# A two-layer graph network on one core: the order of small steps between TensorE's blocks

## The chip, the cores and the metric

The kernel runs on one core of a Trainium2 chip. The metric is the device time of one execution in microseconds. Five engines have their own instruction streams and wait for one another by semaphores: TensorE (PE in the rows, its weight loads PEld), VectorE (DVE), ScalarE (ACT), GpSimd (POOL) and SyncE (SP), which here issues every DMA.

## The reference

```python
h = jnp.maximum(_layernorm(x, axis=-1), 0.0)
x = x + _L0_gnn_ref(h, adj, ...)     # 12-head attention inside each graph, masked and biased by adj
h = jnp.maximum(_layernorm(x, axis=-1), 0.0)
x = x + _L1_gnn_ref(h, adj, ...)     # two layers of the one below
...
u = jnp.einsum('bid,bjd->bij', h, h) / temper
a = jax.nn.softmax(u, axis=-1)
delta = a * adjacency_matrix
attn = delta / (jnp.sum(delta, axis=-1, keepdims=True) + 1e-10)
hl = h @ wl.T + b_l
hs = h @ ws.T + b_s
hr = h @ wr.T + b_r
ctx = (attn * upper) @ hl + diag_a[..., None] * hs + (attn * lower) @ hr
o = (ctx - mean) / jnp.sqrt(var + LN_EPS) * g + beta
return (jax.nn.relu(o), None)
```

`x` is 128 graphs of 64 nodes with 384 features, float32.

## The kernel before

A unit is four graphs, 256 nodes, as two tiles of 128 rows (t = 0, 1); there are 32 units. Every float32 matmul operand is split into a float16 high half and the float16 remainder (`_hi`, `_lo`), and each product is made of three float16 matmuls. The high half comes from ScalarE and the low half from GpSimd or VectorE, by subtraction.

The work is a software pipeline over iterations i, written out by hand: on each engine `body(i)` lists the steps of several units in a fixed order. Unit u0 = i passes the attention layer ("QK", "V", "S", "O" on TensorE). Unit uE = i - 1 passes the first graph layer, called E: its weights times `hT_E` ("DE"), then the context ("CE"). Unit uF = i - 2 passes the second, F: transposes of the normalized `c_E` on TensorE ("TF"), "DF", "CF". Unit uO = i - 3 gets its output. `x_ln`, the input of unit i + 2, is normalized and split into `h_nat` in the same iteration. Iterations -2 to 3 and 30 to 34 are written out, 4 to 29 are a hardware loop of the same body. The letters U and A are the similarity of E and F together and the flip (transposition) of their attention matrices.

An iteration on TensorE before the change: QK, V block 0, TF, V block 1, DE blocks 0 and 1, S, U, DE 2, six DF blocks, DE 3, A, O, DE 4, DE 5, CF, CE. The eight PSUM banks are shared by a table (`BANKS`); `wait_bank` finds from the order in `FILLS` which reader a block has to wait for.

Two chains join the end of one iteration to the front of the next. For layer F: CE, then on VectorE the sum `c_E` (`add_same`), its statistics and their aggregate `mv_E`, on GpSimd `inverse_root` (`ve_E`, `neg_mean_E`, `rstd_E`, `shift_E`), on ScalarE `norm_apply`, and then TF. For layer E: GpSimd adds the attention result to `x_res`, VectorE makes its statistics, GpSimd its root, ScalarE `z_nat` and `z1` (`relu_split`), GpSimd subtracts them (`first_layer_lo`, one step for each tile), and SP turns `z_nat` into `hT_E` with one DMA transpose; then DE can start. SP works its DMA list in order too.

In `iterations`:

```python
            for i in SPECIAL_FIRST:
                body(i)
            with eng.Fori(*LOOP) as i:
                body(i)
            for i in SPECIAL_LAST:
                body(i)
```

Of the kernel before, what the change touches and what calls it, by code (L numbers as in the profile page):

```python
# [57 lines left out]
def wround(r, which):  # L58
# [10 lines left out]
    [("QK", k) for k in range(3)] + [("V", 0), ("TF", 0), ("TF", 1), ("V", 1)]  # L69
# [42 lines left out]
def build(nc, x, adj, weights, cols, rows, biases, beta, out):  # L112
    U = x.shape[0] // UG
    ctx = ExitStack()
    with ctx:  # L115
# [172 lines left out]
        def _(sp):  # L288
# [26 lines left out]
            def body(i):  # L315
# [39 lines left out]
                if is_first(i + 1):  # L355
                    for n in range(3, 9):
                        load_weight(n)
                    for r in range(2):
                        for half, at in ((slice(0, N), 0), (slice(N, P), 2)):
                            sp.dma_start(bias_rows[half, r, 0, :], biases[3 * r + at, :].partition_broadcast(N))\  # L360
                              .then_inc(bias_in, 16)
                        sp.dma_start(bias_rows[:, r, 1, :], biases[3 * r + 1, :].partition_broadcast(P)).then_inc(bias_in, 16)
                if live(i):
                    sp.wait_ge(sem["v_hi"], due("v_hi", i))
                    sp.wait_ge(sem["v_lo"], due("v_lo", i))
                    for g in range(G):
                        own = slice(g * N, (g + 1) * N)
                        for half in range(2):
                            sp.dma_start(v_dup[half * N:(half + 1) * N, g, :, :, :, :], v_both[own, :, :, :, :])\
                              .then_inc(sem["v_dup"], 16)  # L370
                if live(uO):
# [37 lines left out]
        def _(pe):  # L409
# [132 lines left out]
            def body(i):  # L542
# [64 lines left out]
        def _(act):  # L607
# [15 lines left out]
            def norm_split(u):  # L623
# [5 lines left out]
                for t in range(T):  # L629
                    nc.scalar.activation(h_nat[:, :, 0, t, :], x_ln[:, t, :].rearrange("p (c d) -> p c d", c=C), ACT.Relu,  # L630
                                         bias=shift["0"][:, t:t + 1], scale=rstd["0"][:, t:t + 1])\
                        .then_inc(sem["hA_hi"], 1)
                    nc.scalar.activation(x_ln[:, t, :], x_ln[:, t, :], ACT.Relu, bias=shift["0"][:, t:t + 1],
                                         scale=rstd["0"][:, t:t + 1]).then_inc(sem["hA_full"], 1)
# [15 lines left out]
            def weigh_hi(stage_, u, t):  # L650
# [4 lines left out]
                for gr in range(G):  # L655
# [64 lines left out]
            def body(i):  # L720
# [29 lines left out]
                if is_first(u0):  # L750
                    norm_split(1)
# [12 lines left out]
                if live(i + 2) and not is_first(i + 1):  # L764
                    norm_split(i + 2)
                if is_first(i + 2):
                    split_weights(range(3))
# [431 lines left out]
```

## Time and profile before

| | |
|---|---|
| median of 3 runs | 1291.44 us (1291.44 to 1293.48) |
| the profiled execution | 1294.09 us, span 1292.4 us |
| TensorE busy | 1175.3 us, 91% of the span |
| GpSimd busy | 1043.6 us, 81% |
| VectorE busy | 960.7 us, 74% |
| ScalarE busy | 740.1 us, 57% |
| DMA engines, mean share | 57% |

The shares are means over a start of about 100 us, 28 nearly equal iterations, and a drain of about 75 us in which TensorE has fewer units to work on. Busy time of TensorE is modelled at the ends of matmuls, so two neighbours can overlap in the rows. In the timeline rows, a bracket at the end tells how long the engine stood idle and what ended that.

### The profile page before, as it was taken

To read this page: it belongs to the slowest core of one execution; us is meant where nothing else is said; L and a number is where in the kernel's file an instruction comes from. 1 tells how busy PE (TensorE), PEld (TensorE's weight loads), DVE (VectorE), ACT (ScalarE), POOL (GpSimd) and SP (SyncE) were. 2 spreads that over 40 slices of the span, in tenths; PEclk is the share of its full clock that TensorE was granted. 3 is DMA by queue.
4 is the path that set the end of the run, shared out by engine and by line. 5 is a ranking of instruction groups with operands and counts; after the bars stand their busy time and mean duration, and the time that the engine had idled before them with its cause. 6 is when DMAs were issued, how large, how long until landed. Compare 5 with 4: busy or idle time off the path is not lost. (4 is left out here: it accounts for less than half of the span.)

```text
span 1292.4 us, 45528 instructions
## 1 busy us (share of the span) xinstructions
PE 1175.3 (91%) x16832; PEld 812.6 (63%) x16832; DVE 960.7 (74%) x2052; ACT 740.1 (57%) x1662; POOL 1043.6 (81%) x1271
## 2 busy tenths in 40 slices
PE   3369999999999999999999999999999999999774
PEld 2346666666666666666666666666666666666543
DVE  3646787877778787777887877778787777877742
ACT  4436656566665655566656566665656566565432
POOL 3557888889888888888888889888888888887753
PEclk9579999999999999999999999999999999999987
DMA  9466665556656555666555556656555665654411
GB/s 273 95 118 140 133 131 124 126 129 143 151 138 145 114 120 125 150 139 150 136 122 116 132 136 143 151 131 140 115 123 127 144 150 140 145 114 106 104 30 39
DMA packets 394108, 167.51 MB, mean 130 GB/s; under 512 B 340816, under 2 KB 385744, under 8 KB 394064
## 3 DMA queue, kind: packets, MB, share of 16 engines
q1 hardware_dynamic: 394064, 166.91, 56.5%
q8 instruction: 29, 0.48, 0.2%
q14 instruction: 15, 0.12, 0.0%
HBM read 52.83 MB, written 25.17 MB: 60 GB/s over the span
## 5 line engine op out<-in xcount | busy, mean ns | idle before, releaser
L1036 DVE TENSOR_TENSOR d_full<-bank,bias_rows 128x384 f32<-128x384 f32 x256 | 141.9, 554 | 129.2 <-PE bank L462 128.9
L462 PE MATMUL bank<-w_hi,hT_E 128*64 128x384 f16 x1536 | 208.9, 333 | 4.8 <-issue 3.7
L462 PE MATMUL bank<-w_hi,hT_F 128*64 128x384 f16 x1536 | 200.9, 330 | 0.0
L424 PE MATMUL bank<-hT_A,w_hi 128*128 128x256 f16 x1152 | 192.2, 274 | 0.0
L424 PE MATMUL bank<-hT_A,w_lo 128*128 128x256 f16 x576 | 158.2, 275 | 17.9 <-DMA hT_A<-h_nat 17.9
L852 POOL TENSOR_TENSOR d_half_F<-d_full,d_half_F 128x384 f16<-128x384 f32 x128 | 120.0, 959 | 21.6 <-ACT d_half_F L657 21.6
L852 POOL TENSOR_TENSOR d_half_E<-d_full,d_half_E 128x384 f16<-128x384 f32 x128 | 115.9, 916 | 15.9 <-ACT d_half_E L657 15.7
L462 PE MATMUL bank<-w_lo,hT_E 128*64 128x384 f16 x768 | 128.8, 331 | 0.0
L462 PE MATMUL bank<-w_lo,hT_F 128*64 128x384 f16 x768 | 127.4, 328 | 0.0
L462 PEld LDWEIGHTS bank<-w_hi,hT_E 128*64 128x64 f16 x1536 | 89.0, 111 | 59.4 <-issue 25.4
L657 ACT CAST d_half_E<-d_full 128x384 f16<-128x384 f32 x128 | 66.5, 519 | 103.6 <-DVE d_full L1036 100.8
L462 PEld LDWEIGHTS bank<-w_hi,hT_F 128*64 128x64 f16 x1536 | 87.7, 110 | 55.0 <-issue 20.0
L424 PEld LDWEIGHTS bank<-hT_A,w_hi 128*128 128x128 f16 x1152 | 113.4, 98 | 13.4
L702 ACT ACTIVATE p_nat<-s 128x768 f16<-128x768 f32 x64 | 54.0, 843 | 114.5 <-POOL s L875 114.5
L644 ACT ACTIVATE z_nat<-x_res,shift,rstd 128x384 f16<-128x384 f32 x64 | 44.8, 699 | 120.3 <-POOL shift L828 120.3
L875 POOL TENSOR_TENSOR s<-s,s_max 128x768 f32<-128x768 f32 x64 | 94.6, 1479 | 15.6 <-DVE s_max L1061 15.2
L434 PE MATMUL bank<-w_hi,hT_E 128*128 128x384 f16 x384 | 104.8, 328 | 0.0
L434 PE MATMUL bank<-w_hi,hT_F 128*128 128x384 f16 x384 | 104.7, 328 | 0.0
L883 POOL TENSOR_TENSOR p_nat<-s,p_nat 128x768 f16<-128x768 f32 x64 | 104.2, 1648 | 0.3
L434 PE MATMUL bank<-w_hi,hT_A 128*128 128x384 f16 x384 | 103.7, 326 | 0.0
L869 POOL TENSOR_TENSOR z_nat<-z,z_nat 128x384 f16<-128x384 f32 x64 | 58.6, 916 | 50.5 <-ACT z L647 50.5
L903 POOL TENSOR_TENSOR x_res<-x_res,param_rows 128x768 f32<-128x768 f32 x32 | 58.0, 1811 | 34.2 <-DVE y L1096 32.7
(133 smaller groups left out, 3261.4 us busy)
## 6 DMA issues: line engine op xcount, KB each, us to landing
v_dup<-v_both SPq DMA_DIRECT2D x128, 198.0 KB, 4.4
x_ln<-x SPq DMA_DIRECT2D x32, 384.0 KB, 3.7
x_res<-x SPq DMA_DIRECT2D x32, 384.0 KB, 3.1
qx_both<-q_both SPq DMA_DIRECT2D x128, 96.0 KB, 2.3
out<-x_res SPq DMA_DIRECT2D x32, 384.0 KB, 2.5
x_old<-out SPq DMA_DIRECT2D x32, 384.0 KB, 4.9
out<-y SPq DMA_DIRECT2D x32, 384.0 KB, 4.4
adj<-adj SPq DMA_DIRECT2D x64, 64.0 KB, 2.4
```

Of the source, the lines that this page charges most:

```text
L424: last = nc.tensor.matmul(out_ap, wh[:, w, c, m * P:(m + 1) * P], h_[:, c, hh, node0:node0 + nodes], start=(n == 0), stop=(n == 3 * C - 1))
L434: last = nc.tensor.matmul(out_ap, h_[:, c, hh, t * P:(t + 1) * P], wh[:, w, c, :], start=(n == 0), stop=(n == 3 * C - 1))
L462: last = nc.tensor.matmul(out[side * N:(side + 1) * N, 0:D], h_[:, c, hh, at], wh[:, wround(r, which), c, :], start=(n == 0), stop=(n == 3 ...
L644: nc.scalar.activation(z_nat[:, :, 0, t, :], x_res[:, t, :].rearrange("p (c d) -> p c d", c=C), ACT.Relu, bias=shift["1"][:, t:t + 1], sca ...
L657: nc.scalar.copy(d_half[stage_][:, t, gr, 0, :], d_full[:, of, gr, :])\
L702: nc.scalar.activation(p_nat[:, t, :, 0:4:3, :], s[:, t, :, :].rearrange("p a (g k) -> p a g k", g=G), ACT.Exp).then_inc(sem["p_hi"], 1)
L852: nc.gpsimd.tensor_tensor(d_half[stage_][:, t, gr, 1, :], d_full[:, of, gr, :], d_half[stage_][:, t, gr, 0, :], ALU.subtract)\
L869: nc.gpsimd.tensor_tensor(z_nat[:, :, 1, t, :], z1[:, t, :].rearrange("p (c d) -> p c d", c=C), z_nat[:, :, 0, t, :], ALU.subtract).then_i ...
L875: nc.gpsimd.tensor_tensor(rows_of, rows_of, s_max[:, t, :].unsqueeze(2).to_broadcast([P, PAIRS * G, N]), ALU.subtract).then_inc(sem["s_sub ...
L883: nc.gpsimd.tensor_tensor(p_nat[:, t, :, 1:3, :], s[:, t, :, :].rearrange("p a (g k) -> p a g k", g=G), p_nat[:, t, :, 0:4:3, :], ALU.subt ...
L903: nc.gpsimd.tensor_tensor(x_res[:, :, :], x_res[:, :, :], param_rows[:, 0:1, :].to_broadcast([P, T, D]), ALU.add)\
L1036: nc.vector.tensor_tensor(dst, ps(g, 3 * t + which)[:, 0:D], bias_rows[:, r, which // 2, :], ALU.add)\
```

## The change

It changes the order of steps on five engines, and no step itself.

- TensorE: V block 1 before TF (in `FILLS` and in `body`).
- VectorE, at the end of `body`: the sum of E, the sum of F, the statistics of E, the statistics of F; before, the sum and statistics of F, then the sum and statistics of E.
- GpSimd: `inverse_root("0", i + 2)` from ahead of the probabilities to between the two `weigh_lo("F")` calls; `inverse_root("E")` between the two `first_layer_lo` steps, `inverse_root("F")` behind them; both `attention_input_lo` steps at the end; the scaling of the biases (once) from the start of unit 0's iteration to behind its probabilities.
- ScalarE: `attention_scale`, the second F cast and `attention_hi` ahead of the next input's `norm_split`, which is cut into its two tiles and laid around the last E cast.
- SP (once, at the start): the last three weights and the biases are loaded behind unit 0's `v_dup` copies, and the biases come first.

```diff
@@ TensorE
                 if live(u0):
                     values(i, 0)
+                    values(i, 1)
                 if live(uF):
                     pe.wait_ge(sem["zE"], due("zE", uF))
                     transposes(i, "TF", "F", c_s["E"], uF)
-                if live(u0):
-                    values(i, 1)
@@ ScalarE
                 if live(uF):
                     weigh_hi("F", uF, 0)
+                if joint_live(v):
+                    attention_scale(v)
+                if live(uF):
+                    weigh_hi("F", uF, 1)
+                if joint_live(v):
+                    attention_hi(v)
+                if live(uE):
+                    weigh_hi("E", uE, 1, (0,))
                 if live(i + 2) and not is_first(i + 1):
-                    norm_split(i + 2)
+                    norm_split(i + 2, 0)
+                if live(uE):
+                    weigh_hi("E", uE, 1, (1,))
+                if live(i + 2) and not is_first(i + 1):
+                    norm_split(i + 2, 1)
...
-                if joint_live(v):
-                    attention_scale(v)
-                if live(uF):
-                    weigh_hi("F", uF, 1)
-                if joint_live(v):
-                    attention_hi(v)
-                if live(uE):
-                    weigh_hi("E", uE, 1)
@@ GpSimd
-                if is_first(u0):
-                    pool.wait_ge(bias_in, 96)
-                    nc.gpsimd.tensor_scalar(bias_rows[:, :, :, :], bias_rows[:, :, :, :], WS, None, ALU.mult)\
-                        .then_inc(bias_scaled, 1)
...
-                if live(i + 2):
-                    inverse_root("0", i + 2)
                 if live(u0):
                     probabilities_lo(u0, 0)
                     probabilities_lo(u0, 1)
                 if joint_live(v):
                     weigh_adjacency(v)
+                if is_first(u0):
+                    pool.wait_ge(bias_in, 96)
...
                 if live(uF):
                     weigh_lo("F", uF, 0)
+                if live(i + 2):
+                    inverse_root("0", i + 2)
+                if live(uF):
                     weigh_lo("F", uF, 1)
-                if live(i + 2):
-                    attention_input_lo(i + 2, 0)
...
                     first_layer_lo(u0, 0)
+                if live(uE):
+                    inverse_root("E", uE)
+                if live(u0):
+                    first_layer_lo(u0, 1)
                 if live(uF):
                     inverse_root("F", uF)
-                if live(u0):
-                    first_layer_lo(u0, 1)
-                if live(uE):
-                    inverse_root("E", uE)
                 if live(i + 2):
+                    attention_input_lo(i + 2, 0)
                     attention_input_lo(i + 2, 1)
@@ VectorE
+                if live(uE):
+                    add_same("CE", "E", uE, v, T)
                 if live(uF):
                     add_same("CF", "F", uF, v, 0)
+                if live(uE):
+                    norm_stats("E", uE, c_s["E"], "c_readyE")
+                if live(uF):
                     norm_stats("F", uF, c_s["F"], "c_readyF")
-                if live(uE):
-                    add_same("CE", "E", uE, v, T)
-                    norm_stats("E", uE, c_s["E"], "c_readyE")
@@ SP
                 if is_first(i + 1):
-                    for n in range(3, 9):
+                    for n in range(3, 6):
                         load_weight(n)
...
```

GpSimd, at the end of the loop's body, before the change, from behind the first z_nat step (tile 0) to the end of the iteration:

```order
L815 ISA
L817 TENSOR_SCALAR ve_F<-mv_F 128x2
L823 TENSOR_TENSOR rstd_F<-ve_F,half_power 128x2
L869 TENSOR_TENSOR z_nat<-z,z_nat 128x3x128
L815 ISA
L817 TENSOR_SCALAR ve_E<-mv_E 128x2
L820 TENSOR_SCALAR neg_mean_E<-mv_E 128x2
L823 TENSOR_TENSOR rstd_E<-ve_E,half_power 128x2
L828 TENSOR_TENSOR shift_E<-neg_mean_E,rstd_E 128x2
L861 TENSOR_TENSOR h_nat<-x_ln,h_nat 128x3x128
```

The same place of GpSimd with the change:

```order
L822 TENSOR_SCALAR ve_E<-mv_E 128x2
L825 TENSOR_SCALAR neg_mean_E<-mv_E 128x2
L828 TENSOR_TENSOR rstd_E<-ve_E,half_power 128x2
L833 TENSOR_TENSOR shift_E<-neg_mean_E,rstd_E 128x2
L874 TENSOR_TENSOR z_nat<-z,z_nat 128x3x128
L820 ISA
L822 TENSOR_SCALAR ve_F<-mv_F 128x2
L828 TENSOR_TENSOR rstd_F<-ve_F,half_power 128x2
L862 REGISTER_ALU
L865 ISA
L866 TENSOR_TENSOR h_nat<-x_ln,h_nat 128x3x128 x2
```

The root of E has moved ahead of the second z_nat step, the root of F behind it, and both h_nat steps stand last.

VectorE, at the end of the loop's body, before the change (`c_E` from the bank is E's self term, the next rows add the contexts):

```order
L1036 TENSOR_TENSOR c_E<-bank,bias_rows 128x384
L1042 ISA
L1044 REGISTER_ALU
L1045 SCALAR_TENSOR_TENSOR c_F<-c_F,diag,bank 128x384 x2
L976 BN_STATS stats_F<-c_F 128x6 x2
L980 BN_AGGR mv_F<-stats_F 128x2 x2
L1045 SCALAR_TENSOR_TENSOR c_E<-c_E,diag,bank 128x384 x2
L976 BN_STATS stats_E<-c_E 128x6 x2
L980 BN_AGGR mv_E<-stats_E 128x2 x2
```

The same place of VectorE with the change:

```order
L1041 TENSOR_TENSOR c_E<-bank,bias_rows 128x384
L1050 SCALAR_TENSOR_TENSOR c_E<-c_E,diag,bank 128x384 x2
L1047 ISA
L1049 REGISTER_ALU
L1050 SCALAR_TENSOR_TENSOR c_F<-c_F,diag,bank 128x384 x2
L981 BN_STATS stats_E<-c_E 128x6 x2
L985 BN_AGGR mv_E<-stats_E 128x2 x2
L981 BN_STATS stats_F<-c_F 128x6 x2
L985 BN_AGGR mv_F<-stats_F 128x2 x2
```

E's add, statistics and aggregate have each moved ahead of F's.

## Rows read from the trace of the kernel before

**Rows 1.** Windows: stretch, length, busy us of each engine, PE clock, DMA.

```profile
core 0: us, PE busy (x) PEld busy (x) DVE busy (x) ACT busy (x) POOL busy (x), PEclk, DMA share, GB/s
623.19:660.59 37.40, 36.29 (x529) 25.07 (x527) 29.64 (x64) 22.66 (x51) 32.27 (x40) 1.00 0.58 134
1146.64:1183.25 36.61, 36.13 (x529) 24.99 (x527) 28.33 (x61) 20.33 (x47) 30.22 (x36) 1.00 0.55 128
```

**Rows 2.** Waits of PE, whole span: us in total, times, longest.

```profile
PE bank L416 <- ACT c_E L620: 37.6, 31, 8.0
...
PE bank L481 <- ACT attn L683: 13.3, 29, 6.9
```

**Rows 3.** Timeline of PE, a steady iteration: start, us, instructions, [idle before].

```profile
652.97 0.63 PE L481 MATMUL bank<-ident,attn 128*128 128x128 f32 x4 [0.22 <-ACT attn L683]
...
659.20 1.42 PE L496 MATMUL bank<-d_half_E,aT 128*64 128x384 f16 x12
660.59 0.28 PE L424 MATMUL bank<-hT_A,w_lo 128*128 128x256 f16 x1
...
666.49 0.33 PE L434 MATMUL bank<-w_hi,hT_A 128*128 128x384 f16 x1
...
668.92 0.88 PE L416 MATMUL bank<-ident,c_E 128*128 128x128 f32 x6 [0.81 <-ACT c_E L620]
669.63 0.33 PE L434 MATMUL bank<-w_hi,hT_A 128*128 128x384 f16 x1
...
671.19 0.35 PE L462 MATMUL bank<-w_hi,hT_E 128*64 128x384 f16 x2
...
677.03 0.74 PE L449 MATMUL bank<-hT_F 128*64 128x64 f16 x36
```

**Rows 4.** Timeline of PE, the end of iteration 30.

```profile
1182.17 1.14 PE L496 MATMUL bank<-d_half_E,aT 128*64 128x384 f16 x12
1183.25 0.28 PE L424 MATMUL bank<-hT_A,w_lo 128*128 128x256 f16 x1
```

**Rows 5.** Timeline of ACT, the attention scale.

```profile
651.55 1.28 ACT L683 ACTIVATE attn<-ea,rden 128x128 f32<-128x128 f32 x4 [2.12 <-POOL ea L843]
```

**Rows 6.** Timeline of POOL, front and end of the steady iteration.

```profile
636.04 1.94 POOL L914 TENSOR_TENSOR hT_F<-hT_full,hT_F 128x256 f16<-128x256 f32 x3
...
664.98 0.92 POOL L869 TENSOR_TENSOR z_nat<-z,z_nat 128x384 f16<-128x384 f32 x1
...
667.01 0.52 POOL L828 TENSOR_TENSOR shift_E<-neg_mean_E,rstd_E 128x2 f32<-128x2 f32 x1
667.49 1.29 POOL L861 TENSOR_TENSOR h_nat<-x_ln,h_nat 128x384 f16<-128x384 f32 x1
669.89 1.81 POOL L903 TENSOR_TENSOR x_res<-x_res,param_rows 128x768 f32<-128x768 f32 x1 [1.12 <-DVE y L1096]
```

**Rows 7.** Timeline of SP, and hT_E's issue to landing between 595 and 712.

```profile
666.04 1.67 SPq L328 DMA_TRANSPOSE hT_E<-z_nat  x1
...
DMA to landing us min/median/max: 3.8/4.0/4.1
```

**Rows 8.** Timeline of DVE, from the end of the iteration to the output.

```profile
660.24 1.13 DVE L1045 SCALAR_TENSOR_TENSOR c_F<-c_F,diag,bank 128x384 f32<-128x384 f32 x2
661.28 1.02 DVE L976 BATCH_NORM_STATS2 stats_F<-c_F 128x6 f32<-128x384 f32 x2
...
664.73 0.25 DVE L980 BATCH_NORM_AGGREGATE mv_E<-stats_E 128x2 f32<-128x6 f32 x2
...
666.86 1.14 DVE L1092 SCALAR_TENSOR_TENSOR y<-c_F,mv_F,param_rows 128x384 f32<-128x384 f32 x2
667.92 1.80 DVE L1096 SCALAR_TENSOR_TENSOR y<-y,rstd_F,param_rows 128x384 f32<-128x384 f32 x2
```

**Rows 9.** Timeline of POOL, start of the kernel (unit 0).

```profile
32.66 4.11 POOL L896 TENSOR_SCALAR bias_rows<-bias_rows 128x1536 f32<-128x1536 f32 x1
...
46.97 0.22 POOL L817 TENSOR_SCALAR ve<-mv 128x2 f32<-128x2 f32 x1 [5.14 <-DVE mv L980]
```

**Rows 10.** The page's first line.

```profile
span 1292.4 us, 45528 instructions
```

More of the change, by code:

```diff
@@ L68 @@
 FILLS = (
-    [("QK", k) for k in range(3)] + [("V", 0), ("TF", 0), ("TF", 1), ("V", 1)]
+    [("QK", k) for k in range(3)] + [("V", 0), ("V", 1), ("TF", 0), ("TF", 1)]
     + [("DE", 0), ("DE", 1)] + [("S", k) for k in range(4)] + [("U", 0), ("DE", 2)] + [("DF", k) for k in range(6)]
@@ L355, in body @@
                 if is_first(i + 1):
-                    for n in range(3, 9):
+                    for n in range(3, 6):
                         load_weight(n)
[L358 to L362, printed above, removed]
                 if live(i):
@@ L370, in body @@
                               .then_inc(sem["v_dup"], 16)
+                if is_first(i):
+                    for r in range(2):
+                        for half, at in ((slice(0, N), 0), (slice(N, P), 2)):
+                            sp.dma_start(bias_rows[half, r, 0, :], biases[3 * r + at, :].partition_broadcast(N))\
+                              .then_inc(bias_in, 16)
+                        sp.dma_start(bias_rows[:, r, 1, :], biases[3 * r + 1, :].partition_broadcast(P)).then_inc(bias_in, 16)
+                    for n in range(6, 9):
+                        load_weight(n)
                 if live(uO):
@@ L628, in norm_split @@
                     act.wait_ge(sem["hA_turned"], due("hA_turned", u - 1))
[L629 to L634, printed above, removed]
+                nc.scalar.activation(h_nat[:, :, 0, t, :], x_ln[:, t, :].rearrange("p (c d) -> p c d", c=C), ACT.Relu,
+                                     bias=shift["0"][:, t:t + 1], scale=rstd["0"][:, t:t + 1]).then_inc(sem["hA_hi"], 1)
+                nc.scalar.activation(x_ln[:, t, :], x_ln[:, t, :], ACT.Relu, bias=shift["0"][:, t:t + 1],
+                                     scale=rstd["0"][:, t:t + 1]).then_inc(sem["hA_full"], 1)
             def relu_split(u):
@@ L648, in relu_split, with weigh_hi @@
                                          scale=rstd["1"][:, t:t + 1]).then_inc(sem["z_full"], 1)
-            def weigh_hi(stage_, u, t):
+            def weigh_hi(stage_, u, t, graphs=range(G)):
                 if live(u - 1):
@@ L654, in weigh_hi @@
                 of = t if stage_ == "E" else 1 - t
-                for gr in range(G):
+                for gr in graphs:
                     act.wait_ge(sem["d_full" + stage_], due("d_full" + stage_, u, 2 * t + gr + 1))
@@ L750, in body @@
                 if is_first(u0):
-                    norm_split(1)
+                    norm_split(1, 0)
+                    norm_split(1, 1)
                     split_weights(range(3, 6))
@@ L763, in body @@
                     weigh_hi("F", uF, 0)
-                if live(i + 2) and not is_first(i + 1):
-                    norm_split(i + 2)
-                if is_first(i + 2):
-                    split_weights(range(3))
-                    act.wait_ge(cols_scaled, 1)
-                if is_first(u0):
-                    split_weights(range(6, 9))
                 if joint_live(v):
@@ L777, in body @@
                 if live(uE):
-                    weigh_hi("E", uE, 1)
+                    weigh_hi("E", uE, 1, (0,))
[3 more added lines that the diff above has]
+                    weigh_hi("E", uE, 1, (1,))
+                if live(i + 2) and not is_first(i + 1):
+                    norm_split(i + 2, 1)
+                if is_first(i + 2):
+                    split_weights(range(3))
+                    act.wait_ge(cols_scaled, 1)
+                if is_first(u0):
+                    split_weights(range(6, 9))
             iterations(act, body)
```

6 lines of the change are left out of this document (4 added, 2 removed).

## The prediction

> **What bounds the kernel now.** I read the busy shares of a steady iteration first, then who TensorE (PE) waits for, then PE's own rows at each wait, then the rows of the engines that answer it. A steady iteration takes 37.40 us and PE is busy for 36.29 of them at a granted clock of 1.00; POOL, next, has 32.27 [rows 1]. So PE sets the pace, and only what shortens its stalls, or adds one, moves the time. In the list of waits PE stands 31 times before the six transposes of `c_E` (37.6 us) and 29 times before the flip of the attention matrix (13.3 us) [rows 2]. Only two of the 31, of up to 8.0 us, and one of the 29, of 6.9 us, are long: they lie in the drain and the start. The others are the same small bites in each iteration.
>
> In one iteration, PE's rows give three bites [rows 3]. *Transposes:* V block 0 starts at 666.49, the transposes at 668.92, 2.43 later, while V block 1, the same work, takes 669.63 to 671.19 = 1.56. So 0.87 is lost; the idle of 0.81 printed there is slightly less, because ends of matmuls are modelled. *Flip:* 0.22 printed, 0.28 on the same correction. *Context E:* from 659.20 to the next QK at 660.59 is 1.39 without printed idle, but 1.08 at iteration 30 (1182.17 to 1183.25) [rows 4], where no input of two units ahead remains to be prepared; the 0.31 is the second tile waiting for its low half. Iteration 30 is a natural check: 36.61 us in all [rows 1].
>
> **The change, part by part.**
>
> *V block 1 ahead of the transposes.* The transposes are due 1.56 later; `c_E` is late by 0.87 now. This alone removes that bite, whatever else moves. PE's work stays the same, and the first DE block moves from 10.60 to 9.73 us after the start of QK.
>
> *POOL's first-norm steps behind the probabilities, ScalarE's attention scale ahead of the next input's split.* ScalarE idles 2.12 for POOL's `ea` before the scale at 651.55 [rows 5]. On POOL the four small steps of one `inverse_root` take about 1.6 (from the end of a z_nat step, 664.98 + 0.91, to the end of `shift_E`, 667.01 + 0.52) [rows 6]. They now come behind `ea`, so the scale comes some 1.5 us earlier; it missed by 0.28. That bite goes. The first `h_nat` subtraction (its twin takes 1.29 at 667.49) leaves the place ahead of `weigh_lo E 1`, and with 2.4 us of POOL work less ahead of it the second low half is there before the second context tile: the 0.31 goes as well. The split of `x_ln`, now between casts of ScalarE, costs nothing, as ScalarE is busy 22.66 of 37.40 [rows 1]; were that cover gone, each half of the split would delay a cast that context E waits for.
>
> With all three bites gone: 37.40 - 1.46 = 35.94 us per iteration.
>
> *What is late next: `hT_E`.* The DE blocks need the DMA transpose of `z_nat`, which SP issues at 666.04, 0.15 behind the second z_nat subtraction (665.89) [rows 6, 7]. In the new order this subtraction stands behind `inverse_root E`, so it waits for VectorE's `mv_E`. Today `mv_E` ends at 664.98, behind F's context, statistics and aggregate [rows 8]. Now: context E's second tile leaves PE at about 660.8; +0.5 for it, +1.04 for F's two adds (the pair starts at 660.24, its follower at 661.28), +1.0 for E's two statistics, +0.4 to the end of the aggregate = 663.75, 1.2 earlier. Then 0.15, + 1.5 to 1.64 for the root, + 0.91: z_nat is done at 666.3 to 666.45, 0.4 to 0.55 later than now. SP issues at 666.45 to 666.6, and such a transpose lands 3.8 to 4.1 after its issue [rows 7]: 670.25 to 670.7. DE is due at 660.59 + 9.73 = 670.32, and PE takes 0.1 to 0.2 to react. So a new wait of 0 to 0.6 us comes in each iteration; I take 0.45, because today's 4.0 was in an iteration with the same traffic around it. Queued behind the moved subtraction are `rstd_F`, both `h_nat` steps and the next `x_res`; behind SP's transpose stand the four `qx` copies (needed 3 us after DE, moved by 0.5, which the shift in the table leaves about a microsecond of room for).
>
> *`rstd_F`, the output rows, `tF_lo`.* VectorE's output steps (1.14 at 666.86, 1.80 at 667.92) [rows 8] now wait for `rstd_F`, about 667.4, so they end near 670.3 instead of 669.72. POOL's next `x_res` add starts where it waited for them (1.12 idle at 669.89) [rows 6], then 0.5 later. The three `hT_F` subtractions end today at 636.04 + 1.94, 14.8 after QK's start at 623.19 [rows 1, 6]; now 15.3. The similarity of F needs them at 677.03 - 660.59 = 16.44 today [rows 3], and 15.6 + 0.45 = 16.0 after. Hidden, with 0.7 left of the present 1.6.
>
> How much the two `h_nat` steps, now side by side, stretch those output steps is open. The row shows a second pair of 1.80 with POOL's 1.29 us `h_nat` (667.49) beside it, against 1.14 for the first pair [rows 6, 8]. If both pairs are stretched they end 0.7 later still, `tF_lo` comes at 16.0 and meets the due time exactly. The Trainium skill ("GPSIMD Engine Reference", Specifications) says that GpSimd's SBUF interfaces are shared with VectorE and contend with VectorE's instructions that have two SBUF inputs. Both pairs are such instructions, so by that rule both would be stretched; the trace agrees for the one that it shows. The sum by the rule would still be at the edge and unchanged.
>
> *Start.* POOL scales the biases for 4.11 us ahead of unit 0's work, and later idles 5.14 for `mv` ahead of its probabilities [rows 9]. Both now come behind the probabilities, but the biases are loaded behind `v_dup`, and unit 1's and 2's inputs and the last weights queue behind the scaling. VectorE has the last weights ahead of unit 0's `x1`, so I put that 2 us later: half of the 4.11, the other half being covered by the earlier probabilities. In unit 1 the root that leaves the path of `ea` gives about 1.6 back at the 6.9 us flip wait [rows 2], and the scale no longer stands behind a split. Net 0, bounds -3 to +3.
>
> *Drain.* The 8.0 us wait for `c_E` [rows 2] gets its `c_E` some 2 us earlier, but the DE block behind it then waits for `hT_E`; the one after it gains little, since the output's ReLU stands ahead of the transposed relus. I take 0.4; bounds 0 to 4.
>
> **Sum.** 26 full iterations (units 4 to 29) at 1.46 - 0.45 = 1.0: 26. Units 2, 3, 30, 31, which have only part of the bites: 2. Drain 0.4, start 0. Total 28.4 us. The profiled execution took 1294.09 (span 1292.4 [rows 10]), so 1265.7; the median of the runs is 1291.44, 2.65 lower, so 1263.
>
> **The rivals.**
> (1) *`hT_E` in time.* If the transpose lands by 670.2 there is no new wait: 1.46 each, 38 + 2.4 = 40, 1251. For it: nothing but the 0.1 by which the early end of my range meets the due time; x_res, loaded earlier, leaves the queues free. Against it: the z_nat step now waits for VectorE and a whole root. The Trainium skill ("DMA: Bandwidth & Descriptors", Anatomy of one DMA) fits a DMA as 2.0 us plus bytes at 436 GB/s, given there for GpSimd's path; for these 393 KB that would be an estimated 2.9 us, a microsecond sooner, and would make this rival the result. The trace's 3.8 to 4.1 disagrees, and I go by it.
> (2) *A second wait on PE.* The bunched `h_nat` steps and the later output push POOL's `tF_lo` past its due time, or the `hT_E` wait is over 0.9: 0.1 to 0.7 of gain per iteration, 1273 to 1289. For it: POOL, 32.27 of now 36.4, has little air left.
> (3) *No change* (within 0.2%, 2.6 us, about what measurement tells from nothing): the new `hT_E` wait eats all of 1.46.
> (4) *Slower.* `tF_lo`, behind `rstd_F`, output, ReLU and two adds, decides from 15.57 + 1.46 = 17.0 on, 2.2 later than today. At 18 it costs 1.0 per iteration: 1317. For that VectorE's output would have to end 2.2 later than now; the working says 0.6 to 1.3.
>
> **How the numbers follow.** Forecast (1256 to 1273): 0.57. Rival 1: 0.13. Rival 2: 0.19. Rival 3: 0.05. Rival 4: 0.06. The range 1253 to 1280 takes the forecast, half of rival 1 and half of rival 2, about 0.8. Faster by over 0.2%: 0.57 + 0.13 + 0.18 = 0.88; same 0.06; slower 0.06.
>
> **What would show each step.** A period near 36.4 with the transposes of `c_E`, the flip and context E free of idle time (context E back at 1.08); PE idle instead before the first DE block, released by the DMA of `hT_E`; `mv_E` done 3.2 us after QK's start; z_nat's second step directly behind `shift_E`; ScalarE's scale about 1.5 us earlier; output steps later by 0.6. The forecast is wrong if DE starts on time, if similarity F shows idle time for `hT_F`, or if the first hundred microseconds have moved by over 3.

## The result, and the profile after

| | before | after |
|---|---|---|
| median | 1292.43 us | 1277.88 us (1277.04 to 1278.4, 4 runs) |
| ratio, 95% interval | | 0.9887 [0.987, 0.9904] |
| span of the profiled execution | 1292.4 us | 1276.6 us |

The change gained 14.6 us; the forecast was 28.4 us, so half of it came. The span is 15.8 us shorter. Units 4 to 29 give 18.5 of that (174.68 to 1146.64 us before, 175.88 to 1129.37 after: 26 iterations at 0.71). Unit 4 starts 1.2 later, iteration 30 gives 0.3, and from the start of iteration 31 to the end it takes 1.7 longer.

Windows after: a steady iteration and iteration 30 (answers to [rows 1]).

```profile
652.59:689.28 36.69, 36.27 (x528) 25.73 (x527) 29.52 (x64) 22.36 (x51) 32.05 (x41) 1.00 0.61 137
1129.37:1165.72 36.35, 36.06 (x528) 25.76 (x526) 28.69 (x60) 20.09 (x47) 31.41 (x38) 1.00 0.55 129
```

Who TensorE waits for, whole span after (answers to [rows 2]):

```profile
PE bank L419 <- ACT c_E L622: 12.1, 2, 6.0
PE bank L465 <- DMA hT_E<-z_nat: 9.6, 24, 2.0
...
PE bank L484 <- ACT attn L683: 5.1, 1, 5.1
```

The small bites ahead of the transposes (31 waits before, 2 now) and of the flip (29, now 1) are gone, and a wait for `hT_E` stands in 24 places. TensorE's timeline after, the same stations as [rows 3]:

```profile
652.59 0.28 PE L427 MATMUL bank<-hT_A,w_lo 128*128 128x256 f16 x1
...
661.42 0.82 PE L419 MATMUL bank<-ident,c_E 128*128 128x128 f32 x6
662.52 0.35 PE L465 MATMUL bank<-w_hi,hT_E 128*64 128x384 f16 x2 [0.28 <-DMA hT_E<-z_nat]
...
667.77 0.76 PE L452 MATMUL bank<-hT_E 128*64 128x64 f16 x36
668.64 0.76 PE L452 MATMUL bank<-hT_F 128*64 128x64 f16 x36
...
687.98 1.36 PE L499 MATMUL bank<-d_half_E,aT 128*64 128x384 f16 x12
689.28 0.28 PE L427 MATMUL bank<-hT_A,w_lo 128*128 128x256 f16 x1
```

Context E to the next QK takes 1.30; it was 1.39 before and 1.08 where nothing waits [rows 4], so 0.2 of that bite is left. The similarity of F starts 0.87 behind that of E (668.64 - 667.77); before it was 0.59, from the row below to 677.03 in [rows 3]. So it is about 0.3 late, although no idle is printed there.

```profile
676.44 0.76 PE L449 MATMUL bank<-hT_E 128*64 128x64 f16 x36
```

GpSimd after, front and end of the row of work (answers to [rows 6]):

```profile
656.45 0.71 POOL L828 TENSOR_TENSOR rstd_E<-ve_E,half_power 128x2 f32<-128x2 f32 x1
657.24 0.19 POOL L833 TENSOR_TENSOR shift_E<-neg_mean_E,rstd_E 128x2 f32<-128x2 f32 x1
657.39 0.92 POOL L874 TENSOR_TENSOR z_nat<-z,z_nat 128x384 f16<-128x384 f32 x1
...
658.58 0.71 POOL L828 TENSOR_TENSOR rstd_F<-ve_F,half_power 128x2 f32<-128x2 f32 x1
659.25 2.10 POOL L866 TENSOR_TENSOR h_nat<-x_ln,h_nat 128x384 f16<-128x384 f32 x2
663.00 1.82 POOL L904 TENSOR_TENSOR x_res<-x_res,param_rows 128x768 f32<-128x768 f32 x1 [1.64 <-DVE y L1101]
...
666.55 1.94 POOL L915 TENSOR_TENSOR hT_F<-hT_full,hT_F 128x256 f16<-128x256 f32 x3
...
673.59 3.25 POOL L888 TENSOR_TENSOR p_nat<-s,p_nat 128x768 f16<-128x768 f32 x2 [0.49 <-ACT s L704]
...
687.60 0.92 POOL L857 TENSOR_TENSOR d_half_E<-d_full,d_half_E 128x384 f16<-128x384 f32 x1
```

VectorE after, the output steps (answers to [rows 8]):

```profile
659.43 2.33 DVE L1097 SCALAR_TENSOR_TENSOR y<-c_F,mv_F,param_rows 128x384 f32<-128x384 f32 x2 [0.29 <-POOL rstd_F L828]
661.69 1.14 DVE L1101 SCALAR_TENSOR_TENSOR y<-y,rstd_F,param_rows 128x384 f32<-128x384 f32 x2
```

The output waits for `rstd_F`, then its first pair takes 2.33, both steps begun while an `h_nat` step runs. Before, this pair took 1.14: the `h_nat` step began at 667.49, when both of its steps were already under way, and one step of the next pair was longer instead [rows 6, 8]. So the `x_res` step begins 10.41 after QK's start (663.00 - 652.59). It was 9.30 before (669.89 - 660.59, [rows 3, 6]). From there GpSimd has one printed pause, of 0.49, up to the last low half of E at 688.52, and QK follows 0.76 behind that.

### The profile page after: what moved, and what is told of

The parts are those of the page before. It is cut to its first block and busy times, and to the rows that moved or that the text cites. A ratio compares the mean times of both kernels' runs of the same rounds, so it can differ in the third digit from the quotient of the medians.

```text
span 1276.6 us, 45591 instructions
## 1 busy us (share of the span) xinstructions
PE 1175.4 (92%) x16832; PEld 832.3 (65%) x16832; DVE 959.2 (75%) x2052; ACT 732.1 (57%) x1662; POOL 1035.1 (81%) x1271
## 5 line engine op out<-in xcount | busy, mean ns | idle before, releaser
L465 PEld LDWEIGHTS bank<-w_hi,hT_E 128*64 128x64 f16 x1536 | 98.9, 112 | 62.0 <-issue 36.2
L465 PE MATMUL bank<-w_lo,hT_E 128*64 128x384 f16 x768 | 134.0, 332 | 0.0
L857 POOL TENSOR_TENSOR d_half_E<-d_full,d_half_E 128x384 f16<-128x384 f32 x128 | 115.9, 916 | 14.7 <-ACT d_half_E L657 14.6
L857 POOL TENSOR_TENSOR d_half_F<-d_full,d_half_F 128x384 f16<-128x384 f32 x128 | 115.1, 920 | 11.9 <-ACT d_half_F L657 11.9
L657 ACT CAST d_half_E<-d_full 128x384 f16<-128x384 f32 x128 | 63.7, 529 | 68.0 <-DVE d_full L1041 67.9
L437 PE MATMUL bank<-w_hi,hT_A 128*128 128x384 f16 x384 | 98.8, 326 | 0.0
L683 ACT ACTIVATE attn<-ea,rden 128x128 f32<-128x128 f32 x128 | 41.0, 390 | 91.2 <-POOL ea L848 74.9
```

Source lines behind the costliest of these rows:

```text
L437: last = nc.tensor.matmul(out_ap, h_[:, c, hh, t * P:(t + 1) * P], wh[:, w, c, :], start=(n == 0), stop=(n == 3 * C - 1))
L465: last = nc.tensor.matmul(out[side * N:(side + 1) * N, 0:D], h_[:, c, hh, at], wh[:, wround(r, which), c, :], start=(n == 0), stop=(n == 3 ...
L657: nc.scalar.copy(d_half[stage_][:, t, gr, 0, :], d_full[:, of, gr, :])\
L683: last = nc.scalar.activation(attn[:, tile, :, :], ea[:, tile, 0:2, :], ACT.Identity, scale=rden[:, tile:tile + 1])
L857: nc.gpsimd.tensor_tensor(d_half[stage_][:, t, gr, 1, :], d_full[:, of, gr, :], d_half[stage_][:, t, gr, 0, :], ALU.subtract)\
```

## The experiments

**The measure that orders them.** From each trace I took, as a mean over 20 iterations, three stretches that add up to the period. *Front*: QK's start to GpSimd's `x_res` step. *Row*: from there to the end of its last `d_half_E` step. *Tail*: from there to the next QK. The three add up to the period in any kernel; what tells something is the tail. In 15 of the 20 kernels it is 0.76 to 0.78, whatever their period. There I take it that TensorE takes up context E's second tile as soon as its low half is there, so that GpSimd's row ends last and every 0.1 of front or row is 0.1 of period. Where the tail is longer, something else waits last. (Idle in row is GpSimd's idle time within the row.)

```
                    time   ratio [95% interval]      front   row   idle in row  tail  period
before              1293.5 1                         9.30   27.31   1.86   0.78   37.39
after               1277.9 0.9887 [0.987, 0.9904]   10.40   25.51   0.81   0.76   36.68
e1_values_only      1269.2 0.9806 [0.9784, 0.9828]   9.32   26.39   1.01   0.77   36.47
e13_tail_on_before  1277.6 0.9886 [0.9866, 0.9905]   9.74   26.24   0.87   0.77   36.75
e4_no_values        1277.4 0.9869 [0.9853, 0.9886]  10.41   25.51   0.81   0.76   36.68
e3_old_start        1276.4 0.9865 [0.9849, 0.9881]  10.40   25.52   0.81   0.76   36.68
e12_start_only      1292.7 0.9997 [0.9987, 1.0007]   9.30   27.32   1.86   0.78   37.40
e2_z_first          1269.4 0.9807 [0.979, 0.9824]   10.16   25.51   0.81   0.76   36.43
e5_tail_old         1256.4 0.9717 [0.9701, 0.9734]   9.83   25.31   0.81   0.90   36.04
x_best2             1258.6 0.9725 [0.9692, 0.9757]   9.87   25.37   0.81   0.88   36.11
e8_vector_tail_only 1297.7 1.0034 [1.0021, 1.0047]  10.69   25.24   0.88   1.35   37.28
e9_gpsimd_tail_only 1307.0 1.0098 [1.0071, 1.0125]  11.49   25.51   0.81   0.76   37.76
e10_small_h         1261.1 0.976  [0.9741, 0.978]    9.10   25.63   0.98   1.35   36.08
e7_root_back        1259.6 0.9738 [0.9709, 0.9767]   9.75   25.49   0.96   0.99   36.23
e6_h_back           1294.8 1.0012 [1.0001, 1.0022]   9.75   26.78   1.46   0.77   37.29
x_tail_h_old        1284.1 0.9924 [0.9909, 0.9939]   9.32   26.90   1.62   0.76   36.98
x_zz_h_back         1286.4 0.9939 [0.9925, 0.9953]   9.50   26.69   1.41   0.76   36.95
x_zz_vector_old     1259.5 0.9748 [0.9729, 0.9768]   9.98   25.50   0.81   0.76   36.24
x_load_behind       1271.0 0.9826 [0.9809, 0.9842]  10.21   25.53   0.81   0.76   36.50
x_load_behind_old   1288.6 0.9965 [0.9951, 0.9979]  10.88   25.52   0.81   0.76   37.16
```

The first line is a longer series of the kernel before; each ratio is against runs of it on the same chip. By its tail the kernel before is paced by a loop through GpSimd's row: 9.30 + 27.31 + 0.78. The front belongs to it, since the `x_res` step waits for the output on VectorE (1.12 of idle before the change [rows 6], 1.64 after).

### One part alone, one part less

```
e1_values_only, on the kernel before:
                     values(i, 0)
+                    values(i, 1)
                 if live(uF):
                     transposes(i, "TF", "F", c_s["E"], uF)
-                if live(u0):
-                    values(i, 1)
e4_no_values, on the changed kernel: the same, reversed
e13_tail_on_before, on the kernel before: only the last hunks of the change,
  VectorE  CE add, CF add, stats E, stats F
  GpSimd   z_nat 1, root E, z_nat 2, root F
```

> The kernel before with one edit: the values' dense block of tile 1 is put ahead of the transposes of the second input's turn; start, vector order, order of GpSimd's steps and last order as before. Theory A (each bite of TensorE has its own cause): only the wait ahead of the transposes goes (0.87 us an iteration in the trace of before), the idle ahead of the flip (0.28) and of context E (0.31) stay, nothing is lost at the start or in the drain, so the period is 36.4 to 36.6 instead of 37.40 us and the time about 1265 to 1270 us, below the changed kernel's 1277.9. Theory B (GpSimd's row of work sets the period, and a wait taken away in one place comes back in another): the wait for the low part of the second input's turn or for the context grows by most of the 0.87, the period stays at 37.1 or more and the time above 1283 us.

> The changed kernel with the dense block of the values put back: tile 1's block behind the transposes of the second input's turn; the rest of the change stays. Theory A: in the changed kernel the compact c_E/c_F work ends some 1.2 us sooner by the other edits (c at about offset 6.3 of an iteration, transposes then due at 7.5), so the move of the values is not needed beside them: time within 3 us of 1277.9. Theory B (this was my prediction's: the move of the values alone removes the wait of 0.87): the wait ahead of the transposes is back in most of its size, period about 37.2 to 37.5, time 1290 to 1300 us.

> The kernel before with the change's tail alone: on VectorE E's context is added and measured ahead of F's statistics, on GpSimd z_nat 1, root E, z_nat 2, root F. Theory A: c_E is there 1.2 us sooner, so the idle of 0.87 ahead of the transposes goes without the values' move; hT_E comes 0.4 later but is due at 9.7, so a wait of 0.4 takes its place; the idle of 0.28 ahead of the flip stays; with only one h_nat step beside the output the low part of the second turn is late by about 0.55, in time; context E's 0.31 stays: period 36.9 to 37.2, time 1278 to 1286 us. Theory B (what this tail gives at the transposes it takes back in full): within 3 us of before.

The values' move alone gains 24 us, more than the whole change. With the rest of the change in place it gains nothing (1277.4 without it). The tail alone gives all that the change gives (1277.6). Its waits:

```profile
PE bank L481 <- ACT attn L683: 13.1, 29, 6.9
PE bank L416 <- ACT c_E L620: 12.1, 2, 6.0
```

The idle ahead of the flip (29 waits) is all there and costs nothing, since the row ends last anyway. Its period is 36.75, a little under what I expected. Neither theory holds as I wrote it: GpSimd's row does set the period (B's premise), and still the wait taken away does not come back (A's numbers). The account that fits the table: the 0.87 at the transposes counts because the attention scores behind them come late by it, VectorE's steps on the scores with them, and GpSimd stands idle for those. Idle in the row is 1.86 before and 1.01 with the values moved. Two of GpSimd's waits before the change, of which the values' move takes away the first and nearly half of the second:

```profile
679.04 1.47 POOL L875 TENSOR_TENSOR s<-s,s_max 128x768 f32<-128x768 f32 x1 [0.44 <-DVE s_max L1061]
681.37 0.23 POOL L817 TENSOR_SCALAR ve<-mv 128x2 f32<-128x2 f32 x1 [0.86 <-DVE mv L980]
```

The tail removes the same 0.87 in another way, through an earlier `c_E`, and gives 0.44 back in front.

### The start

```
e3_old_start: changed kernel, bias loads, last weights' loads and bias scaling in the old places
e12_start_only: kernel before, those three in the new places
```

> The changed kernel with its start undone: the bias scaling on GpSimd and the loads on SP at their places in the kernel before; the iterations keep all of the change. Theory A: the loss of 2.1 to 2.3 us that the two traces show by units 2 and 3 is the start's, so the time is 1275 to 1276 us. Theory B: the order of the iterations makes that loss (unit 2 waits for the query in either), the start only moves it: within 1 us of 1277.9.

> The kernel before with the start of the change alone: bias rows and the last weights loaded behind the doubled values, the biases scaled on GpSimd behind the probabilities and ea. Theory A (the start costs 1.5 to 2.3 us, as the later start of unit 2 in the changed kernel's trace says): 1.5 to 3 us slower than before. Theory B (nothing): within 1 us of before.

By itself the start is worth nothing, as forecast. In the changed kernel unit 2 begins at 102.36 us, at 100.73 with the old start, at 100.06 before and at 98.4 with the start alone. With the old tail it is the other way round: 100.04 with the new start (e5_tail_old below), 100.80 with the old one (x_best2). Whether the start costs 1.5 us in the changed kernel is open: the two intervals overlap.

### The tail's order

```
changed kernel                        VectorE tail   GpSimd tail
as it is                              E ahead of F   z1, root E, z2, root F
e2_z_first                            E ahead of F   z1, z2, root F, root E
e5_tail_old (before's on both)        F ahead of E   z1, root F, z2, root E
e8_vector_tail_only                   E ahead of F   z1, root F, z2, root E
e9_gpsimd_tail_only                   F ahead of E   z1, root E, z2, root F
x_best2 = e5_tail_old with the old start
```

> The changed kernel with the end of an iteration's order on GpSimd changed: both steps of z_nat first, then root F, then root E (the change has z_nat 1, root E, z_nat 2, root F). Theory A (order of the tail): the transfer of hT_E starts about 1.3 us sooner, so the wait of about 0.45 us ahead of the dense block E goes; root F ends about 0.4 us sooner or at the same time, so the output's rows and the low part of the second turn are late by less; period 36.0 to 36.3 instead of 36.69, time 1258 to 1267 us. Theory B (GpSimd is full, order moves waits about): period within 0.15 of 36.69, time within 4 us of the changed kernel's 1277.9.

> The changed kernel with the end of an iteration as in the kernel before, on both engines: VectorE adds and measures F before E, GpSimd goes z_nat 1, root F, z_nat 2, root E. Values first, ScalarE's order, GpSimd's middle, both h_nat steps last and the start are the change's. Theory A (root F behind three other steps makes the output and with it everything up to the second input's turn late): the output's row step on GpSimd starts at about offset 9.5 instead of 10.4, the wait of 0.25 ahead of the scores of F shrinks to 0.1 or less, that ahead of the next query from 0.23 to about 0, the wait for hT_E shrinks from 0.4 to 0.2 (as in the run with values alone); period 36.1 to 36.3, time 1260 to 1265 us. Theory B (the order moves the waits, it does not take them away): period 36.5 or more, time above 1271 us.

> The changed kernel with GpSimd's tail as before (z_nat 1, root F, z_nat 2, root E), VectorE's tail as changed (E ahead of F). Theory A (root F waits for VectorE's late mv_F, at offset 4.6 of an iteration, and z_nat 2 stands behind it): z_nat 2 ends 0.8 us later than in the changed kernel, so the wait for hT_E is 0.8 to 1.1 instead of 0.45, the output's rows start as in the run with z_nat first (10.2); period 36.7 to 37.1, time 1278 to 1291 us. Theory B (GpSimd's order alone makes the loss of 21 us): period 35.9 to 36.1, time 1256 to 1261 us.

> The changed kernel with VectorE's tail as before (F ahead of E), GpSimd's tail as changed (z_nat 1, root E, z_nat 2, root F). Theory A (root E waits for a later mv_E, at offset 4.15, and z_nat 2 and root F stand behind it): wait for hT_E about 0.9, output's rows about 0.8 later than in the changed kernel; period 37.2 to 37.7, time 1295 to 1312 us, slower than the kernel before. Theory B (VectorE's order alone makes the loss): time 1256 to 1261 us.

> The kernel of the run with the old tail and, beside it, the start of the kernel before (bias loads and their scaling in the old places). Theory A (the change's start costs what the run with the old start showed, 1.5 us): 1254 to 1256 us. Theory B (that 1.5 was no more than the spread): 1256 to 1258 us.

The changed kernel's period of 36.68 is 0.84 above an iteration in which TensorE never pauses (35.84, below). With z first the wait for `hT_E` went, but only 0.25 of the 0.84 came, less than expected: the wait moved to the scores of F, because the front was still 10.16. The old tail on both engines removed most of it, 21.5 us below the changed kernel and more than I expected. It has the lowest median of the study, though x_best2's interval overlaps with it. An iteration of its faster kind has TensorE without a pause:

```profile
639.87:675.71 35.84, 35.84 (x528) 25.28 (x527) 29.22 (x64) 22.48 (x51) 32.29 (x40) 1.00 0.62 137
```

GpSimd there:

```profile
643.35 0.71 POOL L828 TENSOR_TENSOR rstd_F<-ve_F,half_power 128x2 f32<-128x2 f32 x1
644.02 0.91 POOL L874 TENSOR_TENSOR z_nat<-z,z_nat 128x384 f16<-128x384 f32 x1
...
646.52 2.48 POOL L866 TENSOR_TENSOR h_nat<-x_ln,h_nat 128x384 f16<-128x384 f32 x2
649.59 1.82 POOL L904 TENSOR_TENSOR x_res<-x_res,param_rows 128x768 f32<-128x768 f32 x1 [0.59 <-DVE y L1101]
```

`rstd_F` is there at 4.2 after QK, long before VectorE comes to the output at 6.0, and the front of this iteration is 9.72. Only one engine's half of the tail is worse than both: the root waits for the other input's statistics with all else queued behind it.

```profile
664.84 0.22 POOL L822 TENSOR_SCALAR ve_F<-mv_F 128x2 f32<-128x2 f32 x1 [1.86 <-DVE mv_F L985]
```

```profile
670.40 0.23 POOL L822 TENSOR_SCALAR ve_E<-mv_E 128x2 f32<-128x2 f32 x1 [1.12 <-DVE mv_E L985]
```

The first row is of VectorE's half alone, the second of GpSimd's half alone. The second came out at the time expected, with a wait for `hT_E` of 1.4 where I had put 0.9. In the first I expected the wait at `hT_E`, and 1278 to 1291 us. It came at the transposes, since root E was now late for `c_E` (55.5 us in 31 waits). The old start on top of the best kernel made no difference that these runs tell.

### The two h_nat steps and the root

```
e10_small_h: changed kernel; from unit 3 on
-  nc.gpsimd.tensor_tensor(h_nat[:, :, 1, t, :], ...
+  nc.gpsimd.tensor_tensor(h_nat[:, :, 1, t, 0:2], ...
e6_h_back: changed kernel, h_nat 1 back behind weigh_lo("F", uF, 1)
x_tail_h_old: e6's move, old tail, old start (left of the change: values, ScalarE, root behind ea)
x_zz_h_back: e6's move, z1, z2, root F, root E, old start
e7_root_back: e5_tail_old, inverse_root("0", i + 2) back ahead of probabilities_lo
```

> The changed kernel with the two h_nat steps on GpSimd cut to 2 of their 128 columns a block from unit 3 on (128x6 instead of 128x384); the other low parts of the attention's input then keep unit 2's values, so that much of the computation is left out. Theory A (the pair of h_nat steps beside VectorE's y steps stretches two of the four from 0.61 to 1.27, and this lateness goes on into the low part of the second turn and the last low half of E): the output's rows on GpSimd start at about 9.2 of an iteration instead of 10.4, the waits of 0.25 ahead of the scores of F and 0.23 ahead of the next query go, that for hT_E (0.4) stays: period 36.15 to 36.35, time 1262 to 1268 us. Theory B (late root F alone): the output's rows start at 10.0 or later, period 36.5 or more, time above 1272 us.

> The changed kernel with one of the two h_nat steps on GpSimd back in the middle of the row (behind the low parts of F's sides), the second stays last. Theory A (the two together stretch VectorE's pair of y from 1.14 to 2.33 us, so they are what makes the output late): the output's row step starts about 0.8 us sooner, the wait ahead of the scores of F goes; but the middle of the row is 0.92 longer up to the last low part of E's sides, so the wait ahead of the next query grows to 0.3 or 0.4; hT_E's 0.45 stays: period 36.5 to 36.7, time 1272 to 1278 us. Theory B (the late root F alone is to blame, the stretching costs nothing): the wait ahead of the scores of F stays at 0.25 and the one ahead of the query grows by up to 0.9: period 37.0 or more, time 1285 or more.

> Values first, with the change's order on ScalarE (attention ahead of the next input's split) and in GpSimd's middle (the next query's root behind ea), and nothing else of the change: tail, h_nat steps and start as before. Against the run with values alone (1269.2) it shows the worth of the middle by itself. Theory A: the idle of 0.28 ahead of the flip goes, the 0.3 ahead of the next query stays: period 36.2 to 36.3, time 1260 to 1264 us. Theory B: the 0.28 comes back ahead of the next query, time within 2 us of 1269.

> The changed kernel with both z_nat steps first and then root F and root E, one h_nat step back in the middle, and the start of the kernel before. Theory A: no wait for hT_E (as with z_nat first alone: 36.43), the output sooner by the unstretched y, so the wait of 0.38 ahead of the scores of F falls to about 0.1, that ahead of the next query grows from 0.2 to about 0.4: period 36.2 to 36.4, time 1260 to 1267 us. Theory B: what is won at F's scores is lost ahead of the query in full, period 36.5 or more, time 1270 us or more.

> The kernel of the run with the old tail (1256.4 us, period 35.86) with one more part undone: GpSimd's root for the input after next goes back ahead of the probabilities. ScalarE's order (attention ahead of the split) stays. Theory A (my prediction's: the root ahead of ea is what the flip waits for): ea ends about 1.5 us later, the idle of about 0.28 ahead of the flip is back, period 36.1 to 36.2, time 1262 to 1267 us. Theory B: with ScalarE's new order and the bites ahead of it gone, the root fills a pause in which GpSimd waits for the exponentials anyway, and the flip is not late: within 3 us of 1256.4.

With `h_nat` cut to 2 columns of 128, so that most of that low half is left out, and nothing moved, the four output steps take 0.61 each and the front falls to 9.10:

```profile
649.91 1.15 DVE L1098 SCALAR_TENSOR_TENSOR y<-c_F,mv_F,param_rows 128x384 f32<-128x384 f32 x2 [0.29 <-POOL rstd_F L828]
650.98 1.14 DVE L1102 SCALAR_TENSOR_TENSOR y<-y,rstd_F,param_rows 128x384 f32<-128x384 f32 x2
```

Root F is as late as in the changed kernel, and the time is 16.8 us less, as theory A had it. The two `h_nat` steps themselves shrink too, from 2.10 together to about 0.2 each, but GpSimd stood idle for the output behind them anyway. So the late root and the stretching each cost little alone and cost together: e10_small_h has the late root alone and a period of 36.08, e5_tail_old the stretching with an early root and 36.04, the changed kernel both and 36.68.

All three kernels with one `h_nat` step back in the middle lost, against the outcome I expected. e6_h_back is 17 us slower than the changed kernel: the output came sooner, as theory A had it (front 9.75), but TensorE then waits 0.9 for the second low half of E in each iteration. What GpSimd waits for in the middle, here in x_tail_h_old:

```profile
687.89 0.91 POOL L863 TENSOR_TENSOR h_nat<-x_ln,h_nat 128x384 f16<-128x384 f32 x1 [0.91 <-ACT x_ln L630]
```

ScalarE's split now stands behind the first cast of E, so this step waits 0.91 for it in the middle of the row (0.65 in e6_h_back). ScalarE's new order is a loss without the move of `h_nat`. The move of `h_nat` without ScalarE's new order was not run. The root's move is worth 0.2 an iteration by the trace. With it undone the flip waits again, though the medians (1259.6 and 1256.4) are hardly apart:

```profile
PE bank L484 <- ACT attn L683: 16.8, 29, 6.9
```

### The last 0.4: the transfer of hT_E

```
x_zz_vector_old: changed kernel, VectorE tail as before, GpSimd z1, z2, root F, root E
x_load_behind: the same, and SP's load of x_res behind the transposing transfer of hT_E
x_load_behind_old: e5_tail_old with that move of the load
```

> The changed kernel with VectorE's tail as before (F ahead of E) and GpSimd's tail both z_nat steps, root F, root E. In the run with the old tail the iterations alternate between 35.81 and 36.25 us, since hT_E lands within 0.2 us of its due time. Theory A: z_nat 2 ends 0.9 us sooner here, rstd_F is still there before VectorE comes to it (6.0), so all iterations take 35.8 to 35.9: time 1250 to 1254 us. Theory B (the slower iterations have another cause, GpSimd's row): time 1255 to 1259 us, as there.

> The kernel with both z_nat steps first and VectorE's tail as before (1259.5 us, iterations mostly 36.25), with SP's load of x_res issued behind the transposing transfer of hT_E instead of ahead of it. In that kernel the transfer is issued a microsecond behind the load and takes 4.3 to 4.7 us instead of the 3.7 to 3.8 of the changed kernel, where it comes 2 us behind. Theory A (the load just ahead slows the transfer): landing 3.7 to 3.9 again, DE starts at 9.58 in every iteration, x_res still there before the output's row step needs it; all iterations 35.8 to 35.9, time 1249 to 1255 us. Theory B (the landing is slow for another reason, or the 0.4 comes from GpSimd's row): landing 4.3 or more or period 36.2 with DE in time, 1257 us or more.

> The kernel with the old tail on both engines (1256.4 us, iterations of 35.81 and 36.25) with the same move of SP's load behind the transfer of hT_E. Theory A: landing 3.7 to 3.8 in every iteration instead of 3.7 to 4.3, so the slower iterations go, unless x_res, now loaded 3 us later, comes later than the 9.7 at which the output's row step needs it: 1250 to 1256 us. Theory B: no change, 1255 to 1259 us.

Each of 20 steady iterations of e5_tail_old takes either 35.8 to 35.9 or 36.2 to 36.3 us. Issuing the transfer sooner did not help, and theory A fell: 0.9 us behind the load of `x_res` it took longer to land. The two rows are of x_zz_vector_old and of x_load_behind, 11 transfers each between 500 and 900 us.

```profile
DMA to landing us min/median/max: 4.3/4.5/4.7
```

```profile
DMA to landing us min/median/max: 3.7/3.7/3.7
```

With the load behind it the transfer lands in 3.7 and DE starts at 9.58 after QK, with no wait. But `x_res` then comes late for its own step (0.75 and 1.51 of idle ahead of it), the front grows to 10.21 and 10.88, and both kernels lose what they gained and more. In x_load_behind_old TensorE also waits 0.3 for the `qx` copies, which now stand behind the load. Theory A was right on the transfer, and wrong on the time.

## Why the prediction was half right

The measured 1277.9 lies outside the forecast's own 1256 to 1273. It is inside the range of 1253 to 1280 only because that range reached into rival 2.

*"PE sets the pace, and only what shortens its stalls, or adds one, moves the time"*, the first step, does not hold. By the tails GpSimd's row ended last before the change and after it (0.78 and 0.76), and a stall of TensorE counted only as far as it lengthened that loop. So the three bites could not be added up one by one.

*The bites at the transposes and the flip* went, as forecast. "This alone removes that bite, whatever else moves" holds too: the values alone bring the period from 37.39 to 36.47. What I did not see is that the tail removes the same bite a second time.

*The new wait for `hT_E`* came at 0.35 (DE at 9.93 instead of 9.58) where 0.45 stood in the sum. `mv_E` was done 3.33 after QK, forecast 3.2; the transfer took 3.7 to 3.8; TensorE began 0.34 behind the landing, where I had put 0.1 to 0.2. Rival 1 did not come about, since every transfer of `hT_E` in the 20 traces took 3.6 or more. The Trainium skill ("DMA: Bandwidth & Descriptors", Anatomy of one DMA) would give an estimated 2.9 for these bytes by its fit for GpSimd's path; the traces of this transfer, on SyncE's queue, do not bear that out.

*"`rstd_F`, the output rows, `tF_lo`. Hidden, with 0.7 left"* is the step that failed. I put the `x_res` step 0.5 later, 9.8 after QK; it was 10.41, 1.1 later. Of this 0.56 is the start of the output (6.28 to 6.84 after QK), which the forecast had, and 0.54 the second stretched step, which it left out. I had this as a bound ("if both pairs are stretched they end 0.7 later still") and took the kinder value. The pieces show it sharply: one step of `y` takes 0.61, and 1.14 to 1.32 when it begins while a full-size `h_nat` step runs. It is the step that begins second that grows, so not each overlap counts: in the new order two steps of `y` begin inside `h_nat` steps, before it was one. The Trainium skill ("GPSIMD Engine Reference", Specifications) says GpSimd's SBUF interfaces contend with VectorE's instructions that have two SBUF inputs. The steps of `y` have two, and the traces agree as far as that: no step of `y` is stretched unless it begins inside an `h_nat` step.

`hT_F` was complete 15.9 after QK (666.55 + 1.94 - 652.59), forecast 15.3, and F's similarity followed E's by 0.87 instead of 0.59. So it was not hidden: it was late by about 0.3, which is one of the signs that the prediction had named. And I asked only about `tF_lo`. The whole row behind it was as late.

*Context E: "with 2.4 us of POOL work less ahead of it ... the 0.31 goes as well"* failed on the same count. Only `h_nat`'s 0.91 left the row; the root's 1.5 moved behind `ea`, still ahead of E's low half. With a front of 9.8 and the measured row and tail the loop would take an estimated 9.8 + 25.51 + 0.76 = 36.07, under the 36.4 forecast, and be hidden indeed. With 10.40 it is 36.68. So by this sum one term, the 0.6 of lateness that I left out, cost 0.3 in each of 26 iterations, 7.5 us. e10_small_h bears it out: the changed kernel without the stretching has a front of 9.10 and takes 1261.1, close to the forecast's 1263.

*The other 5.1 us of shortfall.* Outside the 26 iterations I had +2 for units 2, 3, 30 and 31 and 0 for the start. Up to unit 4 and in iteration 30 it was -0.9. From iteration 31 to the end it was -1.7, where the drain had 0.4. There the transposes' waits fell from 8.0 to 6.0 as forecast, and DE behind them then waited 2.0 for `hT_E`; the last unit's scores waited 5.1 for `hT_F` instead of 3.3. With the old tail the drain is 108.4 us, against 110.9.

*Rival 2* (second wait on TensorE through the bunched `h_nat` steps and the late output, 1273 to 1289) is what happened, at the upper end of its gain per iteration (0.71, it had 0.1 to 0.7); it had 0.19.

## What to carry to other kernels

A kernel whose busiest engine is 97% busy can still be paced by a loop through another engine. Measure, in each iteration and in each kernel, the stretches between the same events (here 9.30, 27.31 and 0.78). If the last hand-over stays the same (here 0.76 to 0.78) while the others change, the bites elsewhere are symptoms, and removing one is worth only what it shortens that loop. Undo each part alone before believing the whole: here one edit of three lines gained 24 us, the whole change 15, and the whole without its tail 37.

## What the runs showed of the hardware

One step of `y` (128x384, two inputs in SBUF) on VectorE takes 0.60 to 0.62 us, and 1.14 to 1.32 when it begins while a full-size `h_nat` subtraction runs on GpSimd. The subtraction takes 0.91 to 0.92, and 0.95 to 1.30 when it begins while a step of `y` runs. Of two that overlap only the second to begin is longer, in every steady iteration of the 19 kernels with full-size steps.

A transposing transfer of 393 KB issued 0.9 us behind a load on the same queue lands 4.2 to 4.7 us after its issue (e2_z_first, x_zz_h_back, x_zz_vector_old, 500 to 900 us). It lands in 3.7 to 4.3 with 1.6 us between them (before, e5_tail_old), and in 3.7 to 3.8 with 2.0 us (the changed kernel) or with the load behind it. It is the load and not the place in the iteration: x_zz_vector_old and x_load_behind issue the transfer at the same place, 4.8 and 4.7 us after QK, and it takes 4.5 and 3.7. Why a load just ahead slows it, no run here shows.
